# A small addition moved from GpSimd to VectorE in two layer norms of a fused two-layer kernel

## The chip, the cores and the metric

The kernel runs as one program on one core of a Trainium2 chip. The core has TensorE (PE; its weight loads are shown apart as PEld), VectorE (DVE), ScalarE (ACT), GpSimd (POOL) and SyncE (SP), each with a queue of its own; semaphores order them against each other. The metric is device time in microseconds (us) of one execution.

## The reference, cut to what matters

32 sequences of 256 tokens, 128 wide. The model has two mixed layers; each multiplies an attention branch by a gated expert branch. The change lies in the first layer's attention branch, which is itself a stack of two transformer layers (two heads of 64):

```python
def _ln(x, g, b):
    m = x.mean(-1, keepdims=True)
    v = ((x - m) ** 2).mean(-1, keepdims=True)
    return (x - m) / jnp.sqrt(v + 1e-05) * g + b

def _layer(x, ...):
    xl = _ln(x, ln1_g, ln1_b)            # the first norm
    ...                                  # q, k, v, rotary, softmax, att
    x = x + att @ wo
    xl2 = _ln(x, ln2_g, ln2_b)           # the second norm
    hid = xl2 @ w1 + b1
    hid = hid * jax.nn.sigmoid(1.702 * hid)
    return x + hid @ w2
```

Beside it the expert branch routes each token to 8 of 64 small experts and adds a shared expert; the second mixed layer (linear attention, 32 experts) follows.

## The kernel before, in words

Tokens are held as tiles of 128 rows; X in SBUF holds all 64 of them. A step works on two sequences (g = 0 and 1), each of TPU = 2 tiles. The program has a first block, `layers()`, for the first mixed layer, and a second block for the rest; the second starts when all engines have left the first. Inside the first block every engine has its order written out by hand, with a semaphore for each hand-over.

Steps 0 to 15 (HALF = 16; "early") run the first transformer layer, with the routing and the shared expert of the other branch. Steps 16 to 31 ("late") run the second transformer layer, while the routed experts are gathered, computed and scattered. A last call, step 32, only finishes the feed-forward part of step 31. TensorE works one step behind on the feed-forward part: step n computes attention of step n and `hidden`/`hidden_out` of step n - 1.

Norms. VectorE takes mean and variance of each row with `bn_stats` and `bn_aggr` (into mv1 for the first norm, mv2 for the second). GpSimd adds eps to the variance, and raises it to the power -0.5; the power is an elementwise operation there with an exponent tile, MHALF4. In early steps GpSimd also negates the mean (nm2) and normalises the rows itself (`norm2`, which writes z2); in late steps it gives back only the reciprocal root (`rstd2`, and `front_late` for the first norm of the step after next), and VectorE normalises (`z2_late`, `z1_late`). TensorE then transposes the rows (`turn2`, L595). A `drain()` on an engine's queue keeps an instruction from reading what the one before it has not yet written.

The lines that matter here. VectorE: `residual` (L1208), `moments` (bn_stats L1214, bn_aggr L1217, which raises stats2), `stats` (L987 and L991, which raises stats1), `z2_late` (L1167), `z1_late` (L1000). GpSimd: `norm2` (add L383, negate L384, power L386, rows L389), `rstd2` (add L395, drain L396, power L397), `front_late` (add L376, drain L377, power L378), `scatter` (L436, an indirect DMA that adds expert rows to memory), `gathers` (L423). TensorE: `turn2` (L595), `queries` (L582), `hidden` (L603).

The late order on VectorE, after the attention of step n: residual of g = 0, result, moments of g = 0, residual of g = 1, z2_late of g = 0, moments of g = 1, stats of the front of step n + 2 (`rows_ahead`), z2_late of g = 1, z1_late of that front (`z1_ahead`). The late order on GpSimd is written in `step_late`: two scatters, rstd2 for g = 0 and 1, front_late, scatter, two gathers, scatter; each scatter first waits until the one before it has landed (semaphore `added`). Step 31 differs: scatter, rstd2 of g = 0, scatter, rstd2 of g = 1. Step 16 has no scatter ahead of its rstd2, and step 30 no front after it.

Of the kernel before, what the change touches and what calls it, by code (L numbers as in the profile page):

```python
# [25 lines left out]
ALU = mybir.AluOpType  # L26
# [9 lines left out]
TPU = S // P  # L36
HALF = B // 2
# [14 lines left out]
EPS = 1e-5  # L52
# [17 lines left out]
def mixed_layers(nc, x, w0, cols, rows, rot, cst, ws, wsd, we0, wd0, w1, we1, out):  # L70
# [10 lines left out]
    with ctx:  # L81
        def sb(name, shape, dt=F32):
            return ctx.enter_context(nc.sbuf_tensor(name, shape, dt))
# [4 lines left out]
        def sems(stage, names):  # L88
            return {n: sem(f"{stage}_{n}") for n in names}
# [10 lines left out]
        def early(shape):  # L100

            return carve(big[:, :], early_at, shape)
# [30 lines left out]
        EPS4 = sb("EPS4", [P, 2 * TPU])  # L133
# [15 lines left out]
        def fronts_through(n):  # L149
            return sum(len(fronts(m)) for m in range(-1, n + 1))  # L150
# [52 lines left out]
        mv1 = early([P, 2, 2 * TPU, 2])  # L203
        st2 = early([P, 2, TPU, 6])
        mv2 = early([P, 2, TPU, 2])
        ve1, rs1 = (early([P, 2, 2, 2 * TPU]) for _ in range(2))
        nm1, rt1 = (early([P, 2, 2 * TPU]) for _ in range(2))
        nm2, ve2, rs2 = (early([P, 2, TPU]) for _ in range(3))
# [40 lines left out]
        def layers():  # L249
            s = sems("layer", ["stats1", "xn", "z1", "zT1", "xl1", "rstd0", "rstd1", "qk", "qk_sb", "v", "v_sb", "scores", "mx", "probs",  # L250
                               "pT", "pT_sb", "pv", "attT", "wo", "stats2", "rstd2", "z2", "zT2", "xl2", "hid", "hT", "y",
                               "xout", "logits", "lg", "lmax", "lexp", "key", "wsum", "wrow", "wordsp", "words", "gu",
                               "sg", "hs", "hsTp", "hsT", "down", "ff", "shift", "fold", "folded", "root", "consts",
                               "firsts", "turned", "listed", "idx", "xeTp", "xeT", "eg", "es", "eh", "ehTp", "ehT",
                               "ey", "ye"])
# [10 lines left out]
            with nc.Block() as block:  # L266
# [78 lines left out]
                def _(pool):  # L345
# [27 lines left out]

                    def front_late(f):
                        pool.wait_ge(s["stats1"], f + 1)
                        pool.tensor_tensor(ve1[:, 0, 0, :], mv1[:, 0, :, 1], EPS4[:, :], ALU.add)  # L376
                        pool.drain()  # L377
                        pool.tensor_tensor(rs1[:, 0, 0, :], ve1[:, 0, 0, :], MHALF4[:, 0:2 * TPU], ALU.pow)\  # L378
                            .then_inc(s["rstd1"], 1)

                    def norm2(n, g):
                        pool.wait_ge(s["stats2"], 2 * n + g + 1)
                        pool.tensor_tensor(ve2[:, g, :], mv2[:, g, :, 1], EPS4[:, 0:TPU], ALU.add)  # L383
                        pool.tensor_scalar(nm2[:, g, :], mv2[:, g, :, 0], -1.0, None, ALU.mult)  # L384
                        pool.drain()
                        pool.tensor_tensor(rs2[:, g, :], ve2[:, g, :], MHALF4[:, 0:TPU], ALU.pow)  # L386
                        pool.drain()
                        for t in range(TPU):
                            last = pool.tensor_scalar(z2[:, g, t, :], R[:, g, t, :], nm2[:, g, t:t + 1], rs2[:, g, t:t + 1],  # L389
                                                      ALU.add, ALU.mult)  # L390
                        last.then_inc(s["z2"], 1)

                    def rstd2(n, g):
                        pool.wait_ge(s["stats2"], 2 * n + g + 1)
                        pool.tensor_tensor(ve2[:, g, :], mv2[:, g, :, 1], EPS4[:, 0:TPU], ALU.add)  # L395
                        pool.drain()  # L396
                        pool.tensor_tensor(rs2[:, g, :], ve2[:, g, :], MHALF4[:, 0:TPU], ALU.pow).then_inc(s["rstd2"], 1)  # L397

                    def token_weights(n):
# [581 lines left out]
                def _(dve):  # L981
                    def stats(n, src):
                        for k, f in enumerate(fronts(n)):
                            if f < HALF:
                                dve.wait_ge(ld_x[f % FRONT_ROOM], 32 * (f // FRONT_ROOM + 1))
                            for t in range(2 * TPU):
                                dve.bn_stats(st1[:, k, t, :], src(f, t))  # L987
                        dve.drain()
                        for k, f in enumerate(fronts(n)):
                            for t in range(2 * TPU):  # L990
                                last = dve.bn_aggr(mv1[:, k, t, :], st1[:, k, t, :])  # L991
                            last.then_inc(s["stats1"], 1)

                    def rows_of(f, t):
# [214 lines left out]
                                                         R[:, g, t, :] if h else x_tile(n % HALF, g, t), ALU.mult, ALU.add)  # L1209
                            dve.drain()  # L1210

                    def moments(g):
                        for t in range(TPU):
                            dve.bn_stats(st2[:, g, t, :], R[:, g, t, :])  # L1214
                        dve.drain()
                        for t in range(TPU):
                            last = dve.bn_aggr(mv2[:, g, t, :], st2[:, g, t, :])  # L1217
                        last.then_inc(s["stats2"], 1)

                    def result(p, g):  # L1220
                        if g == 0 and p < HALF:
# [16 lines left out]
                    def step(n):  # L1238
                        ffn, p = n > 0, n - 1
                        if n == KEYS + 1:  # L1240
                            listed()
                        if n == PICK + 1:
                            fold(1, 6)
                        heads_of(n, 0)
                        heads_of(n, 1)
                        if n == KEYS + 1:
                            places()
                        between(n, 0)
                        largest(n, 0)
                        between(n, 1)  # L1250
                        largest(n, 1)
                        for f in fronts(n):
                            if f >= HALF:
                                z1_late(f)
                        shared_products(n, 0)
                        turned(n, 0, [0])
                        between(n, 2)
                        turned(n, 0, [1])
                        turned(n, 1, [0])
                        if ffn:  # L1260
                            result(p, 0)
                        turned(n, 1, [1])
                        attended(n, 0)
                        if ffn:
                            result(p, 1)
                        attended(n, 1)
                        shared_products(n, 1)
                        sums(n, 0)
                        residual(n, 0)
                        moments(0)  # L1270
                        sums(n, 1)
                        residual(n, 1)
                        moments(1)
                        if n < HALF - 1 and fronts(n + 1):
                            dve.wait_ge(s["z1"], fronts_through(n))
                            stats(n + 1, rows_of)
                        between(n, 3)
                        if n == PICK - 1:
                            dve.wait_ge(ld_late, 48)
                            shifted(1)  # L1280
                            dve.tensor_scalar(W0[:, 1, 1024:1536], W0[:, 1, 1024:1536], 1.0 / GELU, None, ALU.mult)
# [10 lines left out]
                    def step_late(n):  # L1292
                        att, p, i = n < FR, n - 1, n - HALF
                        if att:
                            heads_of(n, 0)
                            heads_of(n, 1)
                            largest(n, 0)
                            largest(n, 1)
                            if n == FR - 1:
                                expert_products(i)  # L1300
                            turned(n, 0)
                            turned(n, 1)
                            attended(n, 0)
                            sums(n, 0)
                        result(p, 0)
                        if att:
                            if n < FR - 1:
                                expert_products(i)
                            attended(n, 1)
                            sums(n, 1)  # L1310
                            residual(n, 0)
                        result(p, 1)
                        if att:
                            moments(0)
                            residual(n, 1)
                            z2_late(n, 0)
                            moments(1)
                            rows_ahead(n + 1)
                            z2_late(n, 1)
                            z1_ahead(n + 1)  # L1320
# [1107 lines left out]
```

## Time and profile before

| what | value |
|---|---|
| time, median of 3 runs | 1254.55 us (1247.43, 1254.55, 1254.67) |
| span of the profiled execution | 1246.1 us |
| TensorE busy in it | 90% |
| VectorE busy in it | 74% |
| ScalarE busy in it | 66% |
| GpSimd busy in it | 52% |

The profile is of one execution: its span runs from the first to the last instruction. What lies around the span is not in the profile; the lowest of the three timed runs is 1.3 us longer than the span, the median 8.5 us longer. Busy time leaves out waiting, and a busy share is a mean over stages with different limits, so the stages are read by themselves below.

### The profile page before, as it was taken

How to read it: one execution, taken by the hardware profiler on the slowest of the kernel's cores; microseconds unless marked ns; L12 is line 12 of the kernel's file. 1: busy time of each engine (PE TensorE's matmuls, PEld its weight loads, DVE VectorE, ACT ScalarE, POOL GpSimd, SP SyncE). 2: the span in 40 equal slices, each digit the busy share in tenths (PEclk: the TensorE clock that was granted, in tenths of full speed). 3: DMA queues.
4: the chain of work that ended last, by engine and by line, in shares of the span. 5: the costliest groups of instructions: out<-in, count | busy, mean ns of one | idle time of the engine just before them, and what ended most of it. 6: DMA issues, size and time to landing. Idle time of an engine off the chain costs nothing. (4 is left out here: it accounts for less than half of the span.)

```text
span 1246.1 us, 25921 instructions
## 1 busy us (share of the span) xinstructions
PE 1124.0 (90%) x8336; PEld 930.8 (75%) x8336; DVE 926.4 (74%) x3340; ACT 822.9 (66%) x1982; POOL 643.1 (52%) x1085
## 2 busy tenths in 40 slices
PE   6999999998999999999999948988989888599993
PEld 4888887777777777777777735767767776499993
DVE  6888877777767777777777646888888887378773
ACT  4787786465565666666666626878778787377771
POOL 6777772311231545454545433566565653357875
PEclk9999999999999999999999978999999999799997
DMA  5543432411220222222222223353443432456761
GB/s 173 199 131 123 163 122 103 145 62 62 104 92 27 45 42 44 47 41 49 41 51 39 34 55 88 120 160 113 154 127 134 153 121 86 148 171 215 241 216 55
DMA packets 131734, 133.82 MB, mean 107 GB/s; under 512 B 17654, under 2 KB 110685, under 8 KB 131600
## 3 DMA queue, kind: packets, MB, share of 16 engines
q1 hardware_dynamic: 116176, 103.25, 26.4%
q0 software_dynamic: 14848, 26.77, 8.0%
q10 hardware_dynamic: 576, 2.15, 0.5%
q8 instruction: 68, 1.11, 0.4%
q14 instruction: 66, 0.54, 0.1%
HBM read 67.89 MB, written 62.13 MB: 104 GB/s over the span
## 5 line engine op out<-in xcount | busy, mean ns | idle before, releaser
L436 POOL DMA_INDIRECT ffn<-big,sidx x64 | 92.3, 1442 | 92.8 <-DMA ffn<-big,sidx 85.4
L613 PE MATMUL ps<-W,big 128*128 128x128 f32 x1024 | 139.8, 280 | 0.0
L1181 DVE TENSOR_REDUCE nmx<-ps 128x2 f32<-128x512 f32 x128 | 82.2, 685 | 72.8 <-PE ps L626 72.5
L613 PEld LDWEIGHTS ps<-W,big 128*128 128x128 f32 x1024 | 124.9, 191 | 12.5 <-issue 10.3
L603 PE MATMUL ps<-big,W 128*128 128x256 f32 x512 | 129.7, 392 | 0.7 <-ACT big L899 0.7
L906 ACT ACTIVATE pr<-ps,nmx 128x256 f32<-128x256 f32 x256 | 117.8, 473 | 7.1 <-DVE nmx L1181 6.9
L2336 POOL DMA_INDIRECT out<-X,io x96 | 103.4, 1077 | 28.3 <-issue 28.3
L899 ACT ACTIVATE big<-ps,COL 128x256 f32<-128x256 f32 x64 | 36.2, 565 | 116.0 <-PE ps L595 116.0
L1189 DVE COPY pT<-ps 128x512 f32<-128x512 f32 x128 | 85.5, 688 | 29.6 <-PE ps L635 28.4
L603 PEld LDWEIGHTS ps<-big,W 128*128 128x128 f32 x512 | 90.5, 194 | 15.3 <-ACT big L899 7.0
L894 ACT ACTIVATE big<-ps,BHS 128x256 f32<-128x256 f32 x256 | 101.3, 497 | 0.5 <-PE ps L603 0.5
L383 POOL TENSOR_TENSOR big<-big,EPS 128x2 f32<-128x2 f32 x32 | 6.7, 208 | 160.4 <-DVE big L1217 159.6
L635 PE MATMUL ps<-CST,pr 128*128 128x128 f32 x512 | 72.4, 273 | 2.0 <-ACT pr L906 2.0
L582 PE MATMUL ps<-big,W 128*128 128x256 f32 x256 | 66.4, 405 | 5.4 <-ACT big L857 5.4
L2250 ACT ACTIVATE pr<-ps 128x256 f32<-128x256 f32 x96 | 36.8, 384 | 48.8 <-PE ps L2177 48.3
L626 PE MATMUL ps<-qk 64*128 64x256 f32 x512 | 68.9, 398 | 0.0
L645 PE MATMUL ps<-pT,v 128*64 128x256 f32 x512 | 65.6, 390 | 3.0 <-DVE pT L1189 2.9
L635 PEld LDWEIGHTS ps<-CST,pr 128*128 128x128 f32 x512 | 58.9, 141 | 3.3 <-ACT pr L906 3.1
L582 PEld LDWEIGHTS ps<-big,W 128*128 128x128 f32 x256 | 48.3, 198 | 15.0 <-issue 6.4
L2192 PE MATMUL ps<-big,pr 128*128 x384 | 58.5, 275 | 0.1
L626 PEld LDWEIGHTS ps<-qk 64*128 64x128 f32 x512 | 45.3, 186 | 17.7 <-issue 14.8
L1494 POOL TENSOR_TENSOR W<-W,EPS 128x2 f32<-128x2 f32 (+1 forms) x48 | 9.7, 203 | 90.3 <-DVE W L1908 47.3
(307 smaller groups left out, 3268.1 us busy)
## 6 DMA issues: line engine op xcount, KB each, us to landing
srt<-big SPq DMA_DIRECT2D x16, 1584.0 KB, 6.3
X<-srt SPq DMA_DIRECT2D x24, 800.0 KB
big<-we SPq DMA_DIRECT2D x16, 768.0 KB, 7.6
big<-we SPq DMA_DIRECT2D x16, 384.0 KB, 3.6
X<-srt SPq DMA_DIRECT2D x24, 256.0 KB
big<-x SPq DMA_DIRECT2D x32, 128.0 KB, 2.7
xw<-X SPq DMA_DIRECT2D x32, 128.0 KB, 2.0
ffn<-big SPq DMA_DIRECT2D x32, 128.0 KB, 2.5
```

Source lines behind the costliest of these rows:

```text
L436: pool.indirect_dma_start(out=ffn0[:, :], out_offset=bass.IndirectOffsetOnAxis(ap=sidx[:, at:at + 1], axis=0), in_=ye[i % 2][half, n // 2, ...
L582: last = pe.matmul(pb[4 + g][:, j * S:(j + 1) * S], attention_weights(n)[j], ring[:, n % RING, g * S:(g + 1) * S], start=True, stop=True)
L603: last = pe.matmul(pb[2 * g + half][:, f % 2 * S:(f % 2 + 1) * S], W0[:, p // HALF, 512 + f * P:512 + (f + 1) * P], zT2[:, g, :], start=Tr ...
L613: last = pe.matmul(pb[4 + g][:, t * C:(t + 1) * C], hT[:, g, f, t * P:(t + 1) * P], W0[:, p // HALF, 1024 + f * C:1024 + (f + 1) * C], sta ...
L626: last = pe.matmul(pb[2 * g + h][:, t * S:(t + 1) * S], qk[d, g, 0, t * P:(t + 1) * P], qk[d, g, 1, :], start=True, stop=True)
L635: last = pe.transpose(pb[2 * g + h][:, k * S + t * P:k * S + (t + 1) * P], pr[:, g, h, t, k * P:(k + 1) * P], ident)
L645: last = pe.matmul(pb[2 * g][d, 0:S], v[:, g, k, d], pT[:, g, h, k, :], start=(k == 0), stop=(k == TPU - 1))
L894: act.activation(hT[:, g, f, :], pb[2 * g + half][:, f % 2 * S:(f % 2 + 1) * S], ACT.Silu, bias=BHS[:, p // HALF, f:f + 1], scale=GELU).th ...
L906: last = act.activation(pr[:, g, h, t, :], pb[2 * g + h][:, t * S:(t + 1) * S], ACT.Exp, bias=nmx[:, g, h * TPU + t:h * TPU + t + 1], accu ...
L1181: last = dve.tensor_reduce(nmx[:, g, h * TPU:(h + 1) * TPU], pb[2 * g + h].rearrange("p (t k) -> p t k", t=TPU), X_AXIS, ALU.max, negate=True)
L1189: dve.tensor_copy(pT[:, g, h, :, :].rearrange("p k q -> p (k q)"), pb[2 * g + h])\
L2336: pool.indirect_dma_start(out=out[:, :], out_offset=bass.IndirectOffsetOnAxis(ap=io[b][:, k:k + 1], axis=0), in_=ob[b][:, k, :], in_offset ...
```

## The change

VectorE adds eps itself, right after `bn_aggr`: in `stats` for late fronts (into ve1), and in `moments` for every step (into ve2); in early steps `moments` also negates the mean (into nm2). Each time a `drain()` goes ahead of the new instructions, and the semaphore that GpSimd waits for is raised by the last of them. GpSimd's `front_late`, `norm2` and `rstd2` lose these instructions and the drain behind them; they start with the power. `front` of the early steps is unchanged.

```diff
@@ front_late, norm2, rstd2 on GpSimd
                     def front_late(f):
                         pool.wait_ge(s["stats1"], f + 1)
-                        pool.tensor_tensor(ve1[:, 0, 0, :], mv1[:, 0, :, 1], EPS4[:, :], ALU.add)
-                        pool.drain()
                         pool.tensor_tensor(rs1[:, 0, 0, :], ve1[:, 0, 0, :], MHALF4[:, 0:2 * TPU], ALU.pow)\
                             .then_inc(s["rstd1"], 1)
 
                     def norm2(n, g):
                         pool.wait_ge(s["stats2"], 2 * n + g + 1)
-                        pool.tensor_tensor(ve2[:, g, :], mv2[:, g, :, 1], EPS4[:, 0:TPU], ALU.add)
-                        pool.tensor_scalar(nm2[:, g, :], mv2[:, g, :, 0], -1.0, None, ALU.mult)
-                        pool.drain()
                         pool.tensor_tensor(rs2[:, g, :], ve2[:, g, :], MHALF4[:, 0:TPU], ALU.pow)
                         pool.drain()
...
                     def rstd2(n, g):
                         pool.wait_ge(s["stats2"], 2 * n + g + 1)
-                        pool.tensor_tensor(ve2[:, g, :], mv2[:, g, :, 1], EPS4[:, 0:TPU], ALU.add)
-                        pool.drain()
                         pool.tensor_tensor(rs2[:, g, :], ve2[:, g, :], MHALF4[:, 0:TPU], ALU.pow).then_inc(s["rstd2"], 1)
@@ stats on VectorE
                             for t in range(2 * TPU):
                                 last = dve.bn_aggr(mv1[:, k, t, :], st1[:, k, t, :])
+                            if f >= HALF:
+                                dve.drain()
+                                last = dve.tensor_scalar(ve1[:, 0, 0, :], mv1[:, 0, :, 1], EPS, None, ALU.add)
                             last.then_inc(s["stats1"], 1)
@@ moments on VectorE
-                    def moments(g):
+                    def moments(n, g):
                         for t in range(TPU):
                             dve.bn_stats(st2[:, g, t, :], R[:, g, t, :])
                         dve.drain()
                         for t in range(TPU):
-                            last = dve.bn_aggr(mv2[:, g, t, :], st2[:, g, t, :])
-                        last.then_inc(s["stats2"], 1)
+                            dve.bn_aggr(mv2[:, g, t, :], st2[:, g, t, :])
+                        dve.drain()
+                        if n < HALF:
+                            dve.tensor_scalar(nm2[:, g, :], mv2[:, g, :, 0], -1.0, None, ALU.mult)
+                        dve.tensor_scalar(ve2[:, g, :], mv2[:, g, :, 1], EPS, None, ALU.add).then_inc(s["stats2"], 1)
```

The four calls of `moments` pass n as well.

## Rows read from the trace of the kernel before

**Rows 1.** The page's first part: busy us, share, instructions.

```profile
PE 1124.0 (90%) x8336; PEld 930.8 (75%) x8336; DVE 926.4 (74%) x3340; ACT 822.9 (66%) x1982; POOL 643.1 (52%) x1085
```

**Rows 2.** By stretch: us, busy us of PE, PEld, DVE, ACT, POOL; granted clock; DMA.

```profile
102.50:125.80 23.30, 23.30 (x186) 20.29 (x186) 19.75 (x84) 17.79 (x47) 17.64 (x42) 1.00 0.41 128
217.20:220.60 3.40, 3.40 (x8) 2.71 (x9) 3.02 (x14) 0.00 (x0) 2.82 (x8) 0.50 0.31 84
403.20:697.70 294.50, 287.95 (x2186) 224.91 (x2184) 218.77 (x715) 194.81 (x518) 153.49 (x168) 1.00 0.23 45
697.70:737.00 39.30, 32.48 (x206) 25.20 (x204) 16.84 (x53) 18.97 (x50) 15.02 (x15) 0.87 0.12 12
```

**Rows 3.** PE's waits from 404 to 712 us: total us, times, longest.

```profile
PE ps L595 <- DVE att L1167: 6.8, 24, 0.5
```

**Rows 4.** VectorE's waits from 424 to 700 us, steps 17 to 30, same columns.

```profile
DVE z L1000 <- POOL big L378: 13.7, 13, 1.1
DVE att L1167 <- POOL big L397: 7.2, 14, 0.8
```

**Rows 5.** VectorE's timeline at the end of step 22: start, us, instruction, [idle before].

```profile
528.52 0.25 DVE L1217 BATCH_NORM_AGGREGATE big<-big 128x2 f32<-128x6 f32 x2
...
529.54 0.61 DVE L1208 SCALAR_TENSOR_TENSOR big<-ps,rsm,big 128x128 f32<-128x128 f32 x2
530.73 0.60 DVE L1167 TENSOR_SCALAR att<-big 128x128 f32<-128x128 f32 x2 [0.57 <-POOL big L397]
...
531.80 0.25 DVE L1217 BATCH_NORM_AGGREGATE big<-big 128x2 f32<-128x6 f32 x2
...
532.87 0.38 DVE L991 BATCH_NORM_AGGREGATE big<-big 128x2 f32<-128x6 f32 x4
533.19 0.60 DVE L1167 TENSOR_SCALAR att<-big 128x128 f32<-128x128 f32 x2
```

**Rows 6.** GpSimd's timeline in the same stretch.

```profile
526.60 1.39 POOL L436 DMA_INDIRECT ffn<-big,sidx  x1 [2.34 <-DMA ffn<-big,sidx]
...
529.97 0.73 POOL L397 TENSOR_TENSOR big<-big,MHALF 128x2 f32<-128x2 f32 x1 [0.92 <-issue]
...
532.46 0.70 POOL L397 TENSOR_TENSOR big<-big,MHALF 128x2 f32<-128x2 f32 x1
```

**Rows 7.** TensorE's timeline in the same stretch.

```profile
531.38 0.44 PE L595 MATMUL ps<-CST,att 128*128 128x128 f32 x2 [0.27 <-DVE att L1167]
...
533.85 0.44 PE L595 MATMUL ps<-CST,att 128*128 128x128 f32 x2 [0.24 <-DVE att L1167]
```

**Rows 8.** Line L436 from 522 to 534 us: from issue to landing.

```profile
DMA to landing us min/median/max: 3.0/3.0/3.0
```

**Rows 9.** VectorE's timeline in an early step: a small instruction behind a drain.

```profile
105.98 0.69 DVE L1051 TENSOR_REDUCE big<-big 128x8 f32<-128x512 f32 x1
106.74 0.20 DVE L1054 RECIPROCAL big<-big 128x8 f32<-128x8 f32 x1
106.86 1.37 DVE L1174 TENSOR_TENSOR qk<-ps,ROT 128x256 f32<-128x256 f32 x4
```

**Rows 10.** Timeline at the end of the first block, from 718 to 745.5 us.

```profile
722.25 1.50 POOL L436 DMA_INDIRECT ffn<-big,sidx  x1 [0.20 <-issue]
...
726.22 0.71 POOL L397 TENSOR_TENSOR big<-big,MHALF 128x2 f32<-128x2 f32 x1 [2.24 <-DMA ffn<-big,sidx]
...
727.63 0.69 PE L595 MATMUL ps<-CST,att 128*128 128x128 f32 x2 [1.47 <-DVE att L1167]
```

**Rows 11.** Timeline of an early step, 102 to 127 us: GpSimd's and VectorE's waits.

```profile
107.02 1.04 POOL L404 TENSOR_TENSOR big<-big 128x512 f32<-128x512 f32 x1 [1.66 <-DVE big L1054]
...
111.11 1.29 DVE L1181 TENSOR_REDUCE nmx<-ps 128x2 f32<-128x512 f32 x2 [1.63 <-PE ps L626]
```

**Rows 12.** Line L389, GpSimd's early second norm: who waited for it.

```profile
  PEld ps L595: 1.2, 3
```

**Rows 13.** Timeline, 300 to 341 us: L384 while VectorE ran its integer tensor_scalar.

```profile
314.23 0.54 POOL L384 TENSOR_SCALAR big<-big 128x2 f32<-128x2 f32 x1
```

More of the change, by code:

```diff
@@ L1269, in step @@
                         residual(n, 0)
-                        moments(0)
+                        moments(n, 0)
                         sums(n, 1)
                         residual(n, 1)
-                        moments(1)
+                        moments(n, 1)
                         if n < HALF - 1 and fronts(n + 1):
@@ L1313, in step_late @@
                         if att:
-                            moments(0)
+                            moments(n, 0)
                             residual(n, 1)
                             z2_late(n, 0)
-                            moments(1)
+                            moments(n, 1)
                             rows_ahead(n + 1)
```

## The prediction

> **What bounds the kernel now.** The page's first part comes first: TensorE is busy 90% of the span and GpSimd 52% [rows 1]. An addition taken from GpSimd is therefore worth nothing by itself; it counts only where somebody who is on the path waits for GpSimd. The second view is busy time by stretch, which separates the three stages that the change touches [rows 2]. In the early step shown, TensorE has no idle time at all (23.30 of 23.30 us). In the late steps it is busy 287.95 of 294.50 us, so 6.55 us are all that can be won there as long as its work stays the same. At the end of the first block it is busy 32.48 of 39.30 us, at a mean granted clock of 0.87 where the early and the late stretch have 1.00.
>
> The third view says what those idle 6.55 us are: TensorE's waits in the late steps have one large row, the transposes of the second norm waiting for VectorE's normalised rows, 6.8 us in 24 times [rows 3]. (That window is a little wider.) VectorE's own waits say who delays VectorE: the power of the second norm, 7.2 us in 14 times, one for each of steps 17 to 30, and the power of the late first norm, 13.7 us in 13 times [rows 4]. The timelines of step 22 put the pieces in order. Residual of g = 1 ends at 530.15 (529.54 + 0.61), VectorE waits, normalises g = 0 from 530.73, then runs moments of g = 1 and the front's statistics without a pause up to the rows of g = 1 at 533.19 [rows 5]. TensorE waits 0.27 us for g = 0 and 0.24 us for g = 1 [rows 7]. The second wait is not GpSimd's doing: the power of g = 1 ran from 532.46 to 533.16 [rows 6], and VectorE finished its statistics only then as well (532.87 + 0.38). **VectorE's chain from the residual to the rows of g = 1 is what TensorE waits for in every late step.**
>
> **What is removed, and the hidden part of it.** On GpSimd the power of g = 0 starts at 529.97 after 0.92 us of idle that no other engine ends [rows 6]. The scatter ahead was issued at 526.60 and lands after 3.0 us [rows 8], at 529.6; the power starts 0.37 us later, and the power of g = 1, with no transfer under way, shows no such idle. I read this as the removed `drain()` waiting for the scatter to land. The change takes that drain away, so the power of g = 0 can start as soon as VectorE has added eps. Then the power of about 0.7 us fits under the residual of g = 1: `bn_aggr` of g = 0 ends at 528.77, the residual at 530.15, 1.38 us later, and both the addition and the residual behind it shift alike. What VectorE is left with is the gap of a drain, 0.07 us (reduce ends at 106.67, reciprocal starts at 106.74 [rows 9]). Freed on VectorE: 7.2 - 14 x 0.07 = **6.2 us**.
>
> **What is added.** Each late step gets three drains with an addition on VectorE: in moments of g = 0, in moments of g = 1, and behind the front's `bn_aggr`. All three stand ahead of the rows of g = 1 in VectorE's order, so all three are on the chain above, and queued behind each are the residual, the statistics and the normalised rows. No row shows a drain with a two-column addition. The nearest is the small reciprocal behind a drain: the instruction after it starts 0.19 us after the end of the one before it [rows 9], where two instructions without a drain overlap by 0.06 us (533.25 against 533.19 [rows 5]); so 0.25 us. The lower bound is the drain's 0.07 plus the pitch of `bn_aggr` (four take 0.38, two take 0.25, so 0.065 each [rows 5]), 0.14 us; the upper one is drain, whole instruction and drain, 0.07 + 0.20 + 0.07 = 0.34 us. I take 0.25. Steps 16 to 29 have 14 x 3 of them; of step 30, which has no front and whose rows of g = 1 follow GpSimd's power directly, I count one. 43 x 0.25 = **10.75 us**. Net in the late steps: 10.75 - 6.2 = **+4.5 us**, 0.3 us a step, which I expect as a longer wait of TensorE at the transpose of g = 1 while the one at g = 0 goes.
>
> **The late first norm.** VectorE waits 1.05 us per step for its power (13.7 / 13 [rows 4]); without GpSimd's addition and its drain (power at 0.4 us after it) this falls to about a half. VectorE reaches the next step's q and k half a microsecond sooner, but nothing on TensorE waits for those in the late steps: the row in [rows 3] is the only large one. I count nothing; were it all on the path, it would give 13 x 0.5 = 6.5 us.
>
> **The end of the first block.** In step 31 a scatter is issued between the two norms. The power of g = 1 waits for it until 726.22, and TensorE stands 1.47 us before the transpose at 727.63 [rows 10]. Without the drain the power can follow the scatter's issue (722.25 + 1.50 = 723.75) and the rows would be there at about 725.1, before TensorE ends its own work at 726.16. So the whole 1.47 us goes, less about 0.1 for the addition in moments of g = 0: **-1.4 us**. The clock in this stretch is partly the lower level; if what follows would have run at 2.4 GHz and now partly runs at 1.2, only half is kept, 0.7 us.
>
> **The early steps.** VectorE gets a drain and two small instructions in each of the two moments, about 0.3 us each (0.25 and one pitch), 0.6 per step; GpSimd loses two instructions and a drain. VectorE's additional time is covered by its wait of 1.63 us for the scores, and GpSimd's later token weights by 1.66 us of idle ahead [rows 11]. Without that cover it would be 16 x 0.6 = 9.6 us. In the other direction there is little: TensorE waited for GpSimd's rows only three times, 1.2 us together [rows 12]. I count 0, between -1.2 and the third rival's price.
>
> **Sum.** +4.5 - 1.4 = +3.1 us. Against the profiled execution: 1246.1 to 1249.2 us of span. What lies around the span I take as unchanged. The median of the runs stands 8.5 us above that span, so I add the 3.1 us to it: **1257.7 us**. With 0.14 us per addition it is 6.0 - 6.2 - 1.4 = -1.6, so 1253.0; with 0.34 and the smaller end gain 14.6 - 6.2 - 0.7 = +7.7, so 1262.3.
>
> **Rivals.**
>
> *VectorE has room for the additions* (faster). VectorE is busy only 74% [rows 1], and if the additions sink into its waits, only the freed time counts: -6.2 - 1.4 = -7.6 us, 1247.0. Against it: in [rows 5] nothing between the residual and the rows of g = 1 is idle but the one wait that the change removes. The Trainium skill (GPSIMD Engine Reference, Engine selection) puts elementwise additions on VectorE, which it calls about twice as fast as GpSimd; by that rule the move pays, and the trace bears it out only for the instruction itself, not for an engine that is on the path. Chance 0.12.
>
> *The wait for the scatter stays* (the change doesn't do what it says; slower). If GpSimd's power is held by the landing itself and not by the drain, the power of g = 0 starts no earlier. The addition of moments of g = 0 then hides in VectorE's wait of 0.51 us on average (7.2 / 14), and the other two cost 14 x 0.5 = 7.0 us, with step 16 0.25 more as it has no such wait; the end gains nothing: +7.3 us, 1261.9. For it speaks that the idle is called issue and no row names the drain. Chance 0.11.
>
> *VectorE's new instructions collide with GpSimd's in the early steps* (slower). One GpSimd instruction of 0.2 us took 0.54 us while VectorE ran a tensor_scalar on SBUF [rows 13], so the two do get in each other's way. If the additions of g = 1 lost 0.3 us to GpSimd's rows of g = 0, it would reach TensorE in the seven steps 8 to 14, which, unlike step 4 in [rows 2], aren't saturated: +2.1 us more, 1259.8. The Trainium skill (SBUF — State Buffer, Who interferes with whom) says that VectorE's tensor_scalar can take the port pair that it shares with GpSimd, and that the loser stands for the whole instruction; the row agrees in kind. Chance 0.05.
>
> *TensorE's clock falls* (slower by much). A stretch of 3.4 us at half clock [rows 2] costs 1.7 us. It decides from the point where the longer wait at the transpose of g = 1 lets the clock fall in each late step: 14 x 1.7 = 24 us more, 1281. Against it: all the late steps kept 1.00 with 2% idle [rows 2], and the forecast makes it 3.7%. Chance 0.04.
>
> **How the numbers follow.** The forecast keeps 0.68. Its own bounds are 1253.0 to 1262.3; the first rival extends the range down to 1247 and the second lies inside, so **1247 to 1263**. One per cent, about what a measurement of this kernel can tell from no change, is 12.5 us; the runs before alone spread over 7.2. Slower by more takes the clock rival and the tail of the additions: 0.07. Faster by more needs the first rival together with a median at the lowest of the runs: 0.04. Within 1%: 0.89.
>
> **What would show it.** Right: no idle ahead of L397 in steps 17 to 30; VectorE's wait at L1167 below 0.1 us for g = 0; TensorE's wait for g = 1 at 0.5 us or more in every late step and none for g = 0; late steps longer by 0.3 us; the transpose at the end without its 1.47 us. Wrong: an unchanged wait for the scatter, additions far from 0.25 us apart, an early step longer than 23.3 us, or a late stretch with a clock below 1.00.

## The result, and the profile after

The changed kernel takes 1258.06 us at the median of six runs (1253.64 to 1259.65). Six runs of the kernel before beside it gave 1249.94 us (1247.17 to 1254.67). The ratio is 1.0060 with an interval of 1.0036 to 1.0084: slower by 0.6%, inside the 1% that the prediction called no change. The profiled execution has a span of 1251.7 us, 5.6 us more than the one before; its own time is 1253.64 us.

The page's first part answers [rows 1]: VectorE is busy 14 us longer, GpSimd 23 us less.

```profile
PE 1120.4 (90%) x8336; PEld 927.7 (74%) x8336; DVE 940.6 (75%) x3452; ACT 822.9 (66%) x1982; POOL 619.8 (50%) x973
```

By stretch, with the columns of [rows 2]: an early step, the late steps from TensorE's queries of step 17 to those of step 31, and from there to the start of the second block.

```profile
102.50:125.80 23.30, 23.30 (x186) 20.28 (x185) 20.27 (x88) 17.81 (x48) 16.89 (x37) 1.00 0.44 137
...
401.90:700.90 299.00, 288.26 (x2187) 224.98 (x2185) 225.70 (x757) 194.83 (x518) 144.61 (x127) 1.00 0.22 44
700.90:743.30 42.40, 31.21 (x206) 24.40 (x204) 18.09 (x56) 18.79 (x50) 14.20 (x12) 0.90 0.11 11
```

The late steps took 294.5 us before and take 299.0. TensorE's work there is the same within 0.3 us (287.95 and 288.26 busy), so 4.2 of the 4.5 us are idle time. The end of the first block went from 40.0 (697.7 to 737.7) to 42.4 us. The second block takes 508.4 and 508.3 us. From the queries of step 0 to those of step 17 it is 388.8 before and 387.9 after. That last pair hides something: before, the granted clock fell twice there to 0.50, the level of 1.2 GHz, at 217.2 [rows 2] and at 312.7, for 3.4 us each, which costs 1.7 us a time; after, it never fell. Without the falls it is 385.4 and 387.9, **2.5 us longer**. TensorE's waits from 200 to 404 us show most of it, first those of the kernel before for VectorE's fold (L1019, in step 10) and its copy of a list (L1147, in step 15), then the same two after (the fold is now L1015, the list L1143):

```profile
PE ps L595 <- DVE W L1019: 1.1, 1, 1.1
PE ps L595 <- DVE big L1147: 1.0, 1, 1.0
```

```profile
PE ps L588 <- DVE big L1143: 1.9, 1, 1.9
PE ps L588 <- DVE W L1015: 1.7, 1, 1.7
```

**In the late steps** TensorE's waits from 404 to 716 us, against [rows 3]:

```profile
PE ps L588 <- DVE att L1163: 10.8, 16, 1.0
```

VectorE's waits from 424 to 704 us, against [rows 4]; no row is left for its normalised rows (now L1163):

```profile
DVE z L996 <- POOL big L376: 9.3, 13, 0.7
```

VectorE's timeline at the end of step 22, against [rows 5]:

```profile
529.23 0.25 DVE L1213 BATCH_NORM_AGGREGATE big<-big 128x2 f32<-128x6 f32 x2
529.55 0.17 DVE L1217 TENSOR_SCALAR big<-big 128x2 f32<-128x2 f32 x1
529.81 0.61 DVE L1204 SCALAR_TENSOR_TENSOR big<-ps,rsm,X 128x128 f32<-128x128 f32 x2
530.50 0.61 DVE L1204 SCALAR_TENSOR_TENSOR big<-ps,rsm,big 128x128 f32<-128x128 f32 x2
531.18 0.60 DVE L1163 TENSOR_SCALAR att<-big 128x128 f32<-128x128 f32 x2
...
532.58 0.17 DVE L1217 TENSOR_SCALAR big<-big 128x2 f32<-128x2 f32 x1
...
533.59 0.38 DVE L984 BATCH_NORM_AGGREGATE big<-big 128x2 f32<-128x6 f32 x4
534.05 0.17 DVE L987 TENSOR_SCALAR big<-big 128x4 f32<-128x4 f32 x1
534.13 0.60 DVE L1163 TENSOR_SCALAR att<-big 128x128 f32<-128x128 f32 x2
535.44 0.86 DVE L996 TENSOR_SCALAR z<-X,big 128x128 f32<-128x128 f32 x3 [0.71 <-POOL big L376]
```

The residual ends at 531.11 and the rows of g = 0 follow at 531.18: the wait of 0.57 us is gone. The three additions (529.55, 532.58, 534.05) stand where the prediction put them. From the front's `bn_aggr` to the rows of g = 1 it is now 0.54 us (533.59 to 534.13), where it was 0.32 (532.87 to 533.19 [rows 5]).

GpSimd and TensorE in the same stretch, against [rows 6, 7]:

```profile
527.01 1.41 POOL L429 DMA_INDIRECT ffn<-big,sidx  x1 [2.37 <-DMA ffn<-big,sidx]
529.81 0.73 POOL L390 TENSOR_TENSOR big<-big,MHALF 128x2 f32<-128x2 f32 x1 [1.40 <-DVE big L1217]
531.84 0.44 PE L588 MATMUL ps<-CST,att 128*128 128x128 f32 x2
...
534.78 0.44 PE L588 MATMUL ps<-CST,att 128*128 128x128 f32 x2 [0.71 <-DVE att L1163]
```

The power of g = 0 starts 2.80 us after the scatter's issue, sooner than a scatter lands (3.0 us [rows 8]), and its idle time has a releaser now: VectorE's addition. TensorE waits nothing for g = 0 and 0.71 us for g = 1, in nearly every late step alike.

**At the end of the first block**, against [rows 10]:

```profile
727.11 0.72 POOL L390 TENSOR_TENSOR big<-big,MHALF 128x2 f32<-128x2 f32 x1 [0.70 <-DVE big L1217]
727.86 0.60 DVE L1163 TENSOR_SCALAR att<-big 128x128 f32<-128x128 f32 x2 [0.85 <-POOL big L390]
...
732.48 1.41 POOL L429 DMA_INDIRECT ffn<-big,sidx  x1 [2.27 <-DMA ffn<-big,sidx]
...
737.94 0.42 DVE L1223 TENSOR_TENSOR X<-ps,big 128x256 f32<-128x256 f32 x1 [0.47 <-PE ps L606]
743.33 0.10 POOL L1486 MEMSET carrier<- 128x4 f32 x1 [9.45 <-POOLq L266]
...
743.41 0.21 DVE L2103 MEMSET W<- 128x32 f32 x4 [5.05 <-PEq L266]
```

The scatter no longer holds the power of g = 1, and the block's last result is ready at 738.36. But the second block starts only at 743.33, and every engine waits for that start. L266 is the block itself: at its end each engine drains before all meet. GpSimd's own row for it, in the view of line L266 (count, duration in ns, start in us), is

```profile
L266 POOLq DRAIN  x1: 7562/7562/7562, 735.5 to 735.5; - x1
```

and in the kernel before it was

```profile
L266 POOLq DRAIN  x1: 205/205/205, 734.1 to 734.1; - x1
```

**A drain of 7.56 us has taken the place of the wait for the scatter.** In the kernel before, GpSimd drained in each of the late norms; in the changed one it goes from step 15 to the end of the block without a single drain, over 92 indirect transfers. That gave the theory that the experiments start from, not yet shown by this one pair: a drain on GpSimd costs about 0.08 us for each indirect transfer since the drain before it.

### The profile page after: what moved, and what is told of

Its sections match the earlier page's. It is cut to its first block and busy times, and to the rows that moved or that the text cites. A ratio compares the mean times of both kernels' runs of the same rounds, so it can differ in the third digit from the quotient of the medians.

```text
span 1251.7 us, 25921 instructions
## 1 busy us (share of the span) xinstructions
PE 1120.4 (90%) x8336; PEld 927.7 (74%) x8336; DVE 940.6 (75%) x3452; ACT 822.9 (66%) x1982; POOL 619.8 (50%) x973
## 3 DMA queue, kind: packets, MB, share of 16 engines
q8 instruction: 68, 1.11, 0.4%
## 5 line engine op out<-in xcount | busy, mean ns | idle before, releaser
L596 PE MATMUL ps<-big,W 128*128 128x256 f32 x512 | 128.4, 389 | 0.7 <-ACT big L892 0.7
L381 POOL TENSOR_TENSOR big<-big,MHALF 128x2 f32<-128x2 f32 x32 | 23.0, 719 | 171.8 <-DVE big L1217 171.8
L596 PEld LDWEIGHTS ps<-big,W 128*128 128x128 f32 x512 | 89.6, 192 | 14.9 <-ACT big L892 7.0
L575 PE MATMUL ps<-big,W 128*128 128x256 f32 x256 | 63.1, 389 | 5.4 <-ACT big L850 5.4
L390 POOL TENSOR_TENSOR big<-big,MHALF 128x2 f32<-128x2 f32 x32 | 22.7, 710 | 71.2 <-DVE big L1217 71.2
L575 PEld LDWEIGHTS ps<-big,W 128*128 128x128 f32 x256 | 46.1, 190 | 14.2 <-issue 6.4
```

The source lines that it names most:

```text
L575: last = pe.matmul(pb[4 + g][:, j * S:(j + 1) * S], attention_weights(n)[j], ring[:, n % RING, g * S:(g + 1) * S], start=True, stop=True)
L596: last = pe.matmul(pb[2 * g + half][:, f % 2 * S:(f % 2 + 1) * S], W0[:, p // HALF, 512 + f * P:512 + (f + 1) * P], zT2[:, g, :], start=Tr ...
```

## The experiments

Each was timed in alternation with the kernel before. "Late" is from the queries of step 17 to those of step 31, "end" from there to the second block.

### A drain in every late step

```
 def step_late(n):
     i = n - HALF
     if i:
+        pool.drain()
         scatter(i - 1, 2)
```

> The changed kernel with one drain on GpSimd's queue at the start of each late step from step 17, ahead of its first scatter, where GpSimd waits about 3 us anyway. Theory (a drain costs about 0.08 us for each indirect DMA issued since the drain before it; the changed kernel has 92 of them behind it at the end of the first block): the drain at the end of the block falls from 7.56 us to about 0.3, the second block starts about 0.4 us after VectorE's last result instead of 4.97 us, so 4.6 us less than the changed kernel; late steps stay at 21.33 us. Rival (the end of the block is held by something else, code loading or the landing of the last scatter): no difference to the changed kernel beyond 0.5 us.

1254.64 us, ratio 1.0033 (1.0018 to 1.0048). Late 299.0 us as in the changed kernel; the end by stretch and the block's drain:

```profile
704.10:741.80 37.70, 31.21 (x206) 24.54 (x204) 18.05 (x56) 18.75 (x50) 14.18 (x12) 0.91 0.12 13
```

```profile
L266 POOLq DRAIN  x1: 208/208/208, 739.1 to 739.1; - x1
```

One line takes 4.7 us off the end, and nothing is lost elsewhere: the drains in the steps hold GpSimd 5 us each at the median, while nobody needs it.

### The drain back in the late second norm

```
 def rstd2(n, g):
     pool.wait_ge(s["stats2"], 2 * n + g + 1)
+    pool.drain()
     pool.tensor_tensor(rs2[:, g, :], ...
```

> The changed kernel with a drain put back into the late second norm on GpSimd, between its wait and the power; the additions stay on VectorE. Theory: the power of g = 0 starts again 0.38 us after the scatter ahead has landed, VectorE waits for it by up to 0.5 us, late steps come to 21.3 to 21.6 us (the longest of all versions), the power of g = 1 in step 31 waits about 2 us for its scatter; the drain at the end of the block falls to about 0.3 us; in sum 0 to 3 us less than the changed kernel. Rival (the removed drain was not what held the power of g = 0): late steps unchanged at 21.33 us with no wait of VectorE at g = 0.

1257.84 us, ratio 1.0058 (1.0038 to 1.0078). VectorE's wait for the power of g = 0 is back, though in a few steps only, since the residual ahead of it is later by one addition:

```profile
DVE att L1164 <- POOL big L391: 1.1, 4, 0.4
```

GpSimd's own timeline shows the wait in every step. From 17 to 30, the power of g = 0 starts 3.3 to 3.5 us after the scatter ahead was issued, as in the kernel before (3.2 to 3.6), where the changed kernel has 2.2 to 3.05; the scatter lands after 3.0 us [rows 8].

Late is 300.4 us, 1.4 more than without. In step 31 TensorE waits 1.11 us for the rows of g = 1 again. The block's own drain is short here, yet the end takes 39.0 us where the experiment above needs 37.7 at the same clock. The drain is what waits for the scatter, and at the end of the block that wait is worth 1.3 us.

### No drain, and the additions stay on GpSimd

The kernel before, with GpSimd waiting for its own addition by a semaphore instead of a drain, in the late second norm and in the late first:

```
-    pool.tensor_tensor(ve2..., EPS4..., ALU.add)
-    pool.drain()
+    pool.tensor_tensor(ve2..., EPS4..., ALU.add).then_inc(s["eps2"], 1)
+    pool.wait_ge(s["eps2"], 2 * (n - HALF) + g + 1)
```

> The kernel before, its additions on GpSimd, with the drains of the late norms (in the late second norm and the late first norm) replaced by a semaphore that GpSimd raises and waits for itself. Nothing is added on VectorE. Theory: the power of g = 0 no longer waits for the scatter and VectorE's chain has no additions, so TensorE's two waits per late step shrink to nearly nothing: late steps of 20.6 to 20.7 us, 6 us less than before over steps 16 to 29; step 31 loses its wait (2 us less), and the drain at the end of the block costs its 92 transfers (4.7 us more): in sum 3 to 4 us less than before. Rival (VectorE's additions are not what lengthens the late steps, GpSimd's path to the power is): late steps of 21.3 us as in the changed kernel.

1248.47 us, ratio 0.9966 (0.9948 to 0.9985): faster than before. By stretch late and end, and TensorE's waits from 430 to 690 us:

```profile
406.90:694.90 288.00, 285.22 (x2186) 225.06 (x2185) 217.96 (x715) 194.59 (x518) 152.82 (x168) 1.00 0.23 46
694.90:737.20 42.30, 31.32 (x206) 24.84 (x204) 17.23 (x53) 18.78 (x50) 14.87 (x15) 0.91 0.11 11
```

```profile
PE ps L595 <- DVE att L1167: 2.3, 13, 0.2
```

Late is 6.5 us shorter than before: that is what the drain's waits were worth, close to the 6.2 us that the prediction had freed on VectorE. A late step takes 20.55 us, 0.77 less than in the changed kernel, and in these steps the only difference between the two is where the three additions run: on VectorE, each behind a drain there, or on GpSimd with a semaphore. That is 0.26 us for each; no run separates VectorE's drain from the addition behind it. The end is the long one again (42.3 us), as it must be without drains.

### Both together

The same kernel with the drain in every late step of the first experiment.

> The kernel before with the semaphore in place of the late norms' drains, and one drain at the start of each late step from step 17. Theory: as with the semaphore alone, but the drain at the end of the block is short: 8 us less than before, the fastest version so far, about 1242 us where before has 1250. Rival (the end of the block is held by something else): the same as with the semaphore alone.

**1243.39 us (1241.33 to 1247.85), ratio 0.9949 (0.9930 to 0.9967): faster than the kernel before by 0.5%, and so than the changed one, whose ratio is 1.0060.**

```profile
403.40:691.40 288.00, 285.18 (x2187) 225.05 (x2185) 217.93 (x716) 194.59 (x518) 152.79 (x169) 1.00 0.23 46
691.40:728.70 37.30, 31.17 (x206) 24.80 (x204) 17.20 (x53) 18.75 (x50) 14.85 (x15) 0.91 0.13 14
```

Its span is 1239.5 us, 6.6 less than before: 6.5 in the late steps and 2.7 at the end are 9.2, and the second block took 2.4 us more in this execution.

### One drain half way

The changed kernel with a single drain, at the start of step 24.

```
 if i:
+    if n == HALF + HALF // 2:
+        pool.drain()
     scatter(i - 1, 2)
```

> The kernel after with one drain on GpSimd at the start of step 24, half way through the late steps (six indirect transfers a step, so about 48 ahead of it and 44 behind it). Price per transfer (about 0.08 us for each transfer since the drain before): the drain at the end of the first block falls from 7.56 us to about 3.6 us, the new drain in step 24 holds GpSimd about 3.8 us, and from the queries of step 31 to the second block it is 38.3 to 38.8 us instead of 42.4. Rival, a fixed price that is paid whenever a drain comes long after the last one: both drains take 7 us or more and the second block starts 42.4 us after the queries of step 31. Second rival, a price for an old backlog that any recent drain clears: under 1.5 us at the end, 37.7 us as with a drain in every step. The late steps stay at 21.3 us but for step 24, in which GpSimd has some 10 us to spare.

A single time, 1254.17 us. The new drain and the block's:

```profile
L437 POOLq DRAIN  x1: 6996/6996/6996, 563.9 to 563.9; - x1
```

```profile
L266 POOLq DRAIN  x1: 3806/3806/3806, 739.6 to 739.6; - x1
```

The end takes 39.0 us, a little over the expected 38.8. The block's drain is halved: neither a fixed price nor a backlog that any recent drain clears, but a price per transfer. Each of the two has 46 transfers behind it. Step 24's drain is 3 us longer than expected: its record starts at 563.9, before the scatter ahead of it (issued at 564.82) has run, and so holds that scatter's landing as well. I had left that out.

### The early steps alone

The kernel before with only `norm2` and the early `moments` changed:

```
 for t in range(TPU):
     last = dve.bn_aggr(mv2[:, g, t, :], st2[:, g, t, :])
+if n < HALF:
+    dve.drain()
+    dve.tensor_scalar(nm2..., -1.0, None, ALU.mult)
+    last = dve.tensor_scalar(ve2..., EPS, None, ALU.add)
 last.then_inc(s["stats2"], 1)
```

> The kernel before with the change in steps 0 to 15 alone: VectorE negates the mean and adds eps in the early moments, GpSimd computes the early power alone; the late steps and the late first norm as before. Theory: the early part is not free, as predicted, but costs 2 to 2.6 us, in the steps where TensorE waits for a result that VectorE makes right behind both moments (the fold of step 9 to 10 and the copy of the list in step 14 to 15); late steps 294.5 us and the end of the first block 40.0 us as before; ratio to before 1.0015 to 1.0025. Rival (the prediction's count): the early part costs nothing, the lateness seen there in the kernel after is that of the clock's short falls, and the steps from 8 to 15 are as long as before once such falls are set aside; ratio 1.000.

1250.34 us, ratio 1.0006 (0.9987 to 1.0026): the time can't tell the two theories apart. The trace can, in part. TensorE's waits from 200 to 404 us for the fold (first row) and the list:

```profile
PE ps L592 <- DVE W L1016: 1.7, 1, 1.7
PE ps L592 <- DVE big L1144: 1.7, 1, 1.7
```

Before, these two were 1.1 and 1.0 us. Late is 294.4 us as before. The end came out otherwise than expected, 38.6 us and not 40.0, though its code is that of the kernel before:

```profile
700.70:739.30 38.60, 31.27 (x206) 24.33 (x204) 17.22 (x53) 18.75 (x50) 15.00 (x15) 0.91 0.11 12
```

TensorE is busy 32.48 us there in the kernel before, at a mean granted clock of 0.87 [rows 2]: its clock stands at 0.50 for some 10 us of that end, here for some 7. That accounts for 1.2 of the 1.4 us between them. The last experiment below, with the same late code, has 40.0 us at 0.87 again; so ends are best compared at the same clock, which is 0.90 or 0.91 in most of the other runs.

### The late steps alone

The changed kernel with the early steps as before.

> The kernel after with the early steps as before: GpSimd adds eps and negates the mean in steps 0 to 15, VectorE adds eps in the late steps and for the late first norm. Theory: late steps 21.3 us (299.0 in all, +4.5), end of the first block 42.4 us (+2.4), the early steps like those of the kernel before; +6.9 us against before apart from short falls of the clock, ratio 1.0045 to 1.006, and about 2 us less than the kernel after. Rival: the early steps were free, then it is level with the kernel after.

1257.03 us, ratio 1.0065 (1.0040 to 1.0090). Late 299.2 us and end 42.3 us:

```profile
405.10:704.30 299.20, 288.25 (x2187) 225.13 (x2185) 225.56 (x757) 194.58 (x518) 144.80 (x127) 1.00 0.22 44
704.30:746.60 42.30, 31.10 (x206) 24.28 (x204) 17.97 (x56) 18.75 (x50) 14.20 (x12) 0.90 0.11 11
```

The longer late steps and the longer end both come with the late part of the change. That the time is not 2 us below the changed kernel's says nothing, as the two ratios' intervals are 3 us wide to each side. Its profiled execution has four falls of the clock in the early steps; without them they take 384.2 us, like before.

### Two additions on VectorE instead of three

The changed kernel with the late first norm's addition, and its drain, back on GpSimd.

```
-    if f >= HALF:
-        dve.drain()
-        last = dve.tensor_scalar(ve1..., EPS, None, ALU.add)
...
 pool.wait_ge(s["stats1"], f + 1)
+pool.tensor_tensor(ve1..., EPS4[:, :], ALU.add)
+pool.drain()
 pool.tensor_tensor(rs1..., ALU.pow)
```

> The kernel after with the addition of the late first norm back on GpSimd, with its drain, so VectorE makes two additions in a late step instead of three. Theory (each addition ahead of the rows of g = 1 costs 0.25 us on the path): late steps of 21.07 us instead of 21.32, TensorE's wait for g = 1 at 0.46 us instead of 0.71, 3.5 us less in the late steps together; GpSimd drains in each late step again, so the end of the first block takes about 37.7 us instead of 42.4. In all 8 us less than the kernel after, ratio to before about 0.998. Rival, the first norm's addition is not on the path, or its return makes VectorE wait 0.4 us longer for GpSimd's power of the first norm and that reaches TensorE: late steps of 21.3 us or more, up to 21.7, and only the end gains.

1251.50 us, ratio 1.0007 (0.9988 to 1.0026). TensorE's waits and VectorE's for the first norm's power, from 430 to 690 us, and the block's drain over 14 transfers:

```profile
PE ps L590 <- DVE att L1162: 5.8, 13, 0.5
...
DVE z L995 <- POOL big L378: 20.4, 13, 1.8
```

```profile
L266 POOLq DRAIN  x1: 1187/1187/1187, 736.1 to 736.1; - x1
```

The wait for g = 1 falls from 0.71 to 0.45 us: **one addition is worth 0.26 us there**, against 0.25 in the prediction. But the late step falls only from 21.32 to 21.15 us. The first norm's power now comes later (VectorE waits 20.4 / 13 = 1.57 us for it instead of 0.71), and TensorE's scores, which stand on VectorE's next q and k, start 1.05 us after the group of matmuls ahead of them started instead of 0.96. So the rival had a part of the truth: of the 0.26 us it takes back 0.1. Late is 296.6 us, and the end 37.4. From the ratio of 1.0060 to 1.0007 is 6.6 us, where 8 were expected.

### The early additions twice

The early-only kernel with the drain and the two small instructions done twice in each early moment.

> The kernel of the early-only run with its addition doubled: in each of the moments of steps 0 to 15 VectorE drains, negates and adds twice over, so that the early steps carry the suspected cost two times; the late steps as before. Theory (TensorE waits for VectorE's fold and for its copy of the list, which stand right behind both moments): TensorE's wait for the fold in step 9 grows again by about as much as it did from before to early-only, from 1.73 to 2.4 us, the one in step 14 from about 1.7 to 2.3 or 2.6 us, the one for the rows of g = 1 in step 7 from 0.32 to 0.6 us; the seven saturated steps 1 to 6 stay at 23.27 us; about 4 us over before apart from short falls of the clock, ratio 1.002 to 1.004. Rival (the early instructions are hidden, and the longer waits seen so far were chance): the waits stay at 1.73 and 1.7 us and the ratio at 1.000 to 1.001.

1254.43 us, ratio 1.0045 (1.0023 to 1.0068). TensorE's waits from 200 to 404 us:

```profile
PE ps L592 <- POOL att L386: 4.2, 7, 1.1
...
PE ps L592 <- DVE W L1016: 2.4, 1, 2.4
PE ps L592 <- DVE big L1144: 0.6, 1, 0.6
```

The fold's wait grew as expected, 1.06, 1.73, 2.36 us. The list's did not: it fell to 0.6, and since it was also 0.2 us or nothing in two kernels whose early steps are as before, no price can be taken from it. What came instead is a wait for GpSimd's normalised rows of g = 1 in seven steps. The saturated steps didn't all hold either (two of the first six took 23.45 us).

The early stretch, from the queries of step 0 to those of step 17, with 1.7 us taken off for each fall of the clock, sorts all eleven profiles: with the early steps as before 385.4, 385.3, 384.2 and 384.2 us (the last less 2.3 us for a longer start), with the changed ones 387.9, 387.6, 387.7, 387.7, 387.2 and 386.8, doubled 392.1. **The early part of the change costs about 2.7 us, and the same amount again costs 4.6.** The 1.7 us per fall are an estimate from [rows 2]; each group spreads over 1.2 us, and the groups do not overlap. The fold's 0.66 us is the only part of the 2.7 with a price of its own. The list's wait is 1.7 to 1.9 us in the six profiles with changed early steps and at most 1.0 in the four with the old ones, so a part may lie there; where the rest lies stays open.

## Why the prediction came out as it did

**The late steps were right**, in mechanism and size. The drain was what waited for the scatter (the second experiment), the wait for g = 0 went, the three additions delay the rows of g = 1 by about 0.25 us each, TensorE's wait moved to g = 1 with 0.71 us (at least 0.5 was forecast), and the stretch grew by 4.5 us. Both parts came out: freed 6.5 us where 6.2 were forecast (294.5 to 288.0, the third experiment), added 11.0 where 10.75 were (288.0 to 299.0). One sign was put too strongly: GpSimd is still idle ahead of the power, 1.40 us in step 22, but it waits for VectorE's addition there. A page of the Trainium skill bears on why [rows 6] named no releaser for the idle time: Perfetto Trace Analysis, DMA Instruction — SWDGE (GPSIMD), says that the record of such a DMA ends when its descriptors are made and not when the data have moved. The trace agrees: 1.39 us of record [rows 6], 3.0 us to landing [rows 8].

**The end of the first block failed**, and with it the sign of a term: -1.4 us became +2.4. The step that failed is to count TensorE's 1.47 us as all that the missing drains change there. That wait did go, and it was worth 1.3 us (the second experiment against the first). But the drain at the end of the block was put at nothing, without a reason. What I had not asked is who else used the removed drains. They had kept the count of undrained transfers at six, and without them the block's own drain pays for 92, which costs 4.7 us (the first experiment). The third part (-1.3 + 4.7 - 1.0 = +2.4) goes with the clock, lower in the profiled execution of the kernel before; against the 38.6 us of the early-only run, at nearly the clock of the changed kernel, the end lost 3.8, near the 3.4 of the first two. The view that would have shown the drain was there: the kernel before ends with a drain of 14.3 us, and 7.9 us of it lie behind the end of the last store's record, with no cover.

**The early steps were not nothing** but +2.5 to +2.7 us, a little above the bound that I had set with the third rival (2.1). Step 4, which I read for cover, is saturated and hid everything [rows 2]. The steps from 7 on are not: TensorE waits in step 10 for VectorE's fold, which stands right behind both moments of step 9, and that wait grew by 0.66 us. I had priced the rival by a collision on the port. That did not come: all 64 additions of the second norm on VectorE took 0.16 to 0.17 us in the changed kernel, and GpSimd's early rows 0.46 us each where they took 0.45. What the fold's wait shows is plain order on VectorE, and twice the work shows how little cover was left.

**The late first norm** at nothing was nearly right: moving its addition saves VectorE 0.3 us of waiting against [rows 4] (0.71 for 1.05), and no gain from that is seen in a late stretch whose growth the additions explain. Its return cost 0.1 us a step in the eighth experiment, with a drain in front.

**The number** is closer than its terms: 1257.7 against 1258.06. Its terms gave +3.1 us, where those of the trace are 2.5 + 4.5 + 2.4 = +9.4, of which two falls of the clock, missing in the profile after, gave 3.4 back, and 0.4 came from an earlier first step: +5.6 of span. The measured ratio is +7.5 us (4.5 to 10.5). The 1257.7 also rest on a median of three runs (1254.55) that lay 4.6 us above that of six. An error of 4.4 us in the sum and one of 4.6 in the base cancelled: that the time came so close is luck.

**The rivals.** "VectorE has room" is out: late steps of 20.55 us with the additions on GpSimd, 21.32 with them on VectorE. Here the rule of the Trainium skill (GPSIMD Engine Reference, Engine selection) that elementwise work belongs on VectorE does not hold. The second norm's addition takes 0.17 us there and 0.19 on GpSimd, far from twice as long, and on VectorE all three are on the path. "The wait for the scatter stays" is out: the power of g = 0 starts 2.2 to 3.05 us behind the scatter's issue, and 3.3 to 3.5 us once the drain is back. The collision is out by the times above. The clock didn't fall in the late steps (1.00 with 3.6% idle).

## What to carry to other kernels

Before a drain is removed, ask two things: what it waited for, and whom it spared the same bill later; a wait on a semaphore for the one result that is needed, with a drain where the engine is idle, won what the change was after without moving any work. When work moves to the less busy of two engines, its price is set by who waits behind it, and cover read from one saturated step says nothing about the others. A forecast on a median of three carries that median's error: put the sum against the profile first.

## What the runs showed of the hardware

In these runs a drain on GpSimd takes longer the more indirect transfers were issued since the last one: 0.21 us for 2, 1.19 for 14, 3.81 for 46, 7.56 for 92, which is about 0.08 us each. In the late steps that number grows with the time since the last drain, so these four alone can't tell the two apart. Two drains that stand alike in every version can. One, ahead of the last stores, comes after 64 transfers and 337 us after the drain before it; the kernel's last comes after 96 stores and 149 us after that one. Both records start while the last transfers are still being issued (each drain with the last transfer ahead of it, in the kernel before):

```profile
L2341 POOLq DRAIN  x1: 7730/7730/7730, 1074.8 to 1074.8; - x1
...
1076.15 0.97 POOL L1537 DMA_INDIRECT srt<-rb,ix  x1 [0.30 <-issue]
```

```profile
L2347 POOLq DRAIN  x1: 14312/14312/14312, 1231.5 to 1231.5; - x1
...
1236.97 0.97 POOL L2336 DMA_INDIRECT out<-X,io  x1 [0.30 <-issue]
```

From the end of the last transfer's record the first takes 5.4 us more and the second 7.9, again 0.08 us for each transfer, although the second had less than half the time. That speaks for the number and against the time. The 7.9 us lie open at the end of the span, in both kernels.

A drain also waits until the last transfer has landed: in the late norms the power behind it starts 3.2 to 3.6 us after the scatter's issue, and the scatter lands after 3.0 us [rows 8]. Behind a fresh scatter a drain over 46 transfers took 7.0 us where 46 landed ones took 3.8. What GpSimd does for each transfer no run shows, and drains among the last stores weren't tried, since GpSimd has only 2 us of waits there between its first store and its last.
